# Longer distances between dependent VectorE operations, and an unrolled GpSimd program, in a graph layer on one core

### Which function is being tuned?

```python
# x [100000, 128] float32, src and dst [25000] int32 (dst sorted), W1 and W2 [128, 128] float32
deg = jnp.maximum(jax.ops.segment_sum(jnp.ones(dst.shape, jnp.float32), dst, num_segments=100000), 1.0)
norm = (deg ** -0.5)[:, None]
h = jnp.maximum(_layernorm(x, axis=-1), 0.0)
h_src, h_dst = h[src], h[dst]
msg = h_src @ W1 + h_src * h_dst @ W2
msg = msg * (norm[src] * norm[dst])
h_N = jax.ops.segment_sum(msg, dst, num_segments=100000) + h @ W1
g = jnp.where(h_N >= 0, h_N, 0.2 * h_N)
g = g / jnp.maximum(jnp.sqrt(jnp.sum(g * g, axis=1, keepdims=True)), 1e-12)
return x + g
```

### What was edited?

On VectorE, the product of a scan's result now follows a leaky operation instead of the scan itself; one leaky quarter moves behind two edge statistics; and the counts and degree operations of the step end are interleaved with single output rows, with the last one (now `norms_of`) split off. GpSimd's loop is written out for all 49 steps, indices are read from the table in place, both staging copies and their semaphores are gone, and the gathers lose their bounds check; the scatters keep theirs.

```diff
--- before.py
+++ after.py
@@ -147,8 +147,6 @@
         idx = sb("idx", [P, STEPS, 3, 2, 2], I32)
         idl = sb("idl", [P, Q, 2], I32)
         nd = sb("nd", [P, Q, 2])
-        stage = sb("stage", [P, XBUFS, 2 * TE], I32)
-        sstage = sb("sstage", [P, BUFS, TE], I32)
         lstage = sb("lstage", [P, 2, 2], I32)
 
         nf16 = sb("nf16", [Q, QW], BF16)
@@ -251,8 +249,6 @@
         out_stored = sems("out_stored")
         late_stored = sems("late_stored")
         scattered = sems("scattered")
-        staged = sem("staged")
-        sstaged = sem("sstaged")
         bn_done = sem("bn_done")
         edge_bn_done = sem("edge_bn_done")
         affine_ready = sem("affine_ready")
@@ -461,69 +457,54 @@
             pool.wait_ge(s_idx, 1)
             row_limit = pool.to_reg(N - 1)
 
-            def gather(to, rows, index, limit, done):
-                pool.indirect_dma_start(out=to, out_offset=None, in_=rows,
-                                        in_offset=bass.IndirectOffsetOnAxis(ap=index, axis=0),
-                                        bounds_check=limit, oob_is_err=False).then_inc(done, 16)
+            def gather(to, index, done):
+                pool.indirect_dma_start(out=to, out_offset=None, in_=x,
+                                        in_offset=bass.IndirectOffsetOnAxis(ap=index, axis=0)).then_inc(done, 16)
 
             def scatter(rows, index, done):
                 pool.indirect_dma_start(out=out, out_offset=bass.IndirectOffsetOnAxis(ap=index, axis=0),
                                         in_=rows, in_offset=None,
                                         bounds_check=row_limit, oob_is_err=False).then_inc(done, 16)
 
-            def stage_gather(s, d):
-
-                pool.tensor_copy(stage[:, s.buf(d, XBUFS), :],
-                                 idx[:, bass.ds(s(d), 1), 0:2, :, :].rearrange("p o a q h -> p (o a q h)")
-                                 ).then_inc(staged, 1)
-
-            def stage_scatter(s, d):
-                pool.tensor_copy(sstage[:, s.buf(d), :],
-                                 idx[:, bass.ds(s(d), 1), 2:3, :, :].rearrange("p o a q h -> p (o a q h)")
-                                 ).then_inc(sstaged, 1)
-
-            def gather_rows(s, i, d):
-
-                b = s.buf(d, XBUFS)
-                if has(i, d - XBUFS):
-                    pool.wait_ge(relu_done, s(d - XBUFS + 1))
-                    pool.wait_ge(f_done, s(d - XBUFS + 1))
-                after = d - XBUFS + 1
-                if has(i, after):
-                    used = s.buf(after, XBUFS)
-                    pool.wait_ge(xs_got[used], s.dma(after, TE, XBUFS))
-                    pool.wait_ge(xd_got[used], s.dma(after, TE, XBUFS))
-                pool.wait_ge(staged, s(d + 1))
-                if has(i, d + 1):
-                    stage_gather(s, d + 1)
+            def row_index(i, a, k):
+
+                return idx[:, i, a, k // 2, k % 2:k % 2 + 1]
+
+            def gather_rows(i):
+
+                s, b = Step(0, i), i % XBUFS
+                if i >= XBUFS:
+                    pool.wait_ge(relu_done, s(1 - XBUFS))
+                    pool.wait_ge(f_done, s(1 - XBUFS))
+                after = i - XBUFS + 1
+                if after >= 0:
+                    pool.wait_ge(xs_got[after % XBUFS], (after // XBUFS + 1) * 16 * TE)
+                    pool.wait_ge(xd_got[after % XBUFS], (after // XBUFS + 1) * 16 * TE)
                 for k in range(TE):
-                    gather(xs[:, b, k, :], x, stage[:, b, k:k + 1], row_limit, xs_got[b])
+                    gather(xs[:, b, k, :], row_index(i, 0, k), xs_got[b])
                 for k in range(TE):
-                    gather(xd[:, b, k, :], x, stage[:, b, TE + k:TE + k + 1], row_limit, xd_got[b])
-
-            stage_gather(Step(0, 0), 0)
-            stage_scatter(Step(0, 0), 0)
-            for i in range(AHEAD):
-                gather_rows(Step(0, i), i, 0)
-            def do(s, i):
-                if has(i, AHEAD):
-                    gather_rows(s, i, AHEAD)
-                if has(i, -3):
-                    b = s.buf(-3)
-                    pool.wait_ge(f_done, s(-2))
-
-                    pool.wait_ge(out_stored[b], s.dma(-3) + more(i, -3))
-                    if has(i, -4):
-                        pool.wait_ge(out_stored[s.buf(-4)], s.dma(-4))
-                    if has(i, -6):
-                        pool.wait_ge(scattered[s.buf(-6)], s.dma(-6, TE))
-                    pool.wait_ge(sstaged, s(-2))
-                    if has(i, -2):
-                        stage_scatter(s, -2)
-                    for k in range(TE):
-                        scatter(oe[:, b, k, :], sstage[:, b, k:k + 1], scattered[b])
-
-            steps(pool, do, STEPS + 2)
+                    gather(xd[:, b, k, :], row_index(i, 1, k), xd_got[b])
+
+            def scatter_rows(i):
+
+                b = i % BUFS
+                pool.wait_ge(f_done, i + 1)
+                pool.wait_ge(out_stored[b], (i // BUFS + 1) * 16 + more(i, 0))
+                if i >= 1:
+                    pool.wait_ge(out_stored[(i - 1) % BUFS], ((i - 1) // BUFS + 1) * 16)
+                if i >= 3:
+                    pool.wait_ge(scattered[(i - 3) % BUFS], ((i - 3) // BUFS + 1) * 16 * TE)
+                for k in range(TE):
+                    scatter(oe[:, b, k, :], row_index(i, 2, k), scattered[b])
+
+            for i in range(STEPS + 3):
+                if i == 0:
+                    for early in range(AHEAD):
+                        gather_rows(early)
+                if i + AHEAD < STEPS:
+                    gather_rows(i + AHEAD)
+                if i >= 3:
+                    scatter_rows(i - 3)
             for b in range(BUFS):
                 n = len(range(b, STEPS, BUFS))
                 pool.wait_ge(scattered[b], 16 * TE * n)
@@ -760,6 +741,9 @@
                 dve.wait_ge(cnt_done, s(d) * 2 + 2)
                 dve.scalar_tensor_tensor(deg[:], cnt[:], 1.0, pe_x[:, 2 * RW:2 * RW + TE], ALU.max, ALU.add
                                          ).then_inc(dg_chain, 1)
+
+            def norms_of(s, d):
+
                 dve.wait_ge(dg_chain, s(d + 1))
                 dve.tensor_tensor(spread[:, s.buf(d, 2), 0:TE], deg[:], ndf[:, bass.ds(s(d) * TE, TE)], ALU.mult
                                   ).then_inc(dg_done, 1)
@@ -781,10 +765,12 @@
                 for k in range(2):
                     count_one(Step(0, 0), 0, half, k)
             degrees(Step(0, 0), 0)
+            norms_of(Step(0, 0), 0)
             for half in range(2):
                 for k in range(2):
                     count_one(Step(0, 0), 1, half, k)
             degrees(Step(0, 0), 1)
+            norms_of(Step(0, 0), 1)
 
             def row_pair(s, d, at, rows):
 
@@ -869,13 +855,11 @@
                     dve.tensor_tensor_scan(agg[:, h, :], same[:, b, :], pe_s[:], start, ALU.mult, ALU.add
                                            ).then_inc(scan_done, 1)
                 if has(i, -1):
-                    hh = s.buf(-1, 2)
+                    dve.wait_ge(u_evac, s() * NQ)
+                    leaky_quarter(s, 0)
                     dve.wait_ge(scan_done, s())
                     dve.wait_ge(hdt_done, s())
-                    dve.tensor_tensor(prod[:, hh, :], agg[:, hh, :], hdt[:, hh, :], ALU.mult).then_inc(prod_done, 1)
-                    dve.wait_ge(u_evac, s() * NQ)
-                if has(i, -1):
-                    leaky_quarter(s, 0)
+                    dve.tensor_tensor(prod[:, h, :], agg[:, h, :], hdt[:, h, :], ALU.mult).then_inc(prod_done, 1)
                 if has(i, 1):
                     stats_edges(s, 1, 0)
                 if has(i, 2):
@@ -886,12 +870,12 @@
                     stats_edges(s, 1, 1)
                 if has(i, 2):
                     count_one(s, 2, 0, 1)
+                if has(i, 1):
+                    stats_edges(s, 1, 2)
+                if has(i, 1):
+                    stats_edges(s, 1, 3)
                 if has(i, -1):
                     leaky_quarter(s, 2)
-                if has(i, 1):
-                    stats_edges(s, 1, 2)
-                if has(i, 1):
-                    stats_edges(s, 1, 3)
                 if has(i, -2):
 
                     dve.wait_ge(ss_done, s(-1))
@@ -946,15 +930,21 @@
                 if has(i, 1):
                     stats_guard(s, 1)
                 if has(i, -2):
-                    out_dense(s, 8, 10)
+                    out_dense(s, 8, 9)
                 if has(i, 2):
                     count_one(s, 2, 1, 0)
                 if has(i, -2):
-                    out_dense(s, 10, 12)
+                    out_dense(s, 9, 10)
                 if has(i, 2):
                     count_one(s, 2, 1, 1)
+                if has(i, -2):
+                    out_dense(s, 10, 11)
                 if has(i, 2):
                     degrees(s, 2)
+                if has(i, -2):
+                    out_dense(s, 11, 12)
+                if has(i, 2):
```

(5 more changed lines are left out.)

### What did one profiled run look like?

One profiled execution on the slowest core, in us unless ns is written; L12 is line 12 of the kernel. 1 busy time (PEld: TensorE's weight loads), 2 busy tenths in 40 slices (PEclk: granted clock), 3 DMA queues, 4 the chain that ended last, 5 costly groups with the idle time before them and its releaser, 6 DMA issues.

```text
span 876.1 us, 21749 instructions
## 1 busy us (share of the span) xinstructions
PE 694.5 (79%) x6300; PEld 670.2 (76%) x6300; DVE 809.6 (92%) x2589; ACT 801.2 (91%) x3190; POOL 644.2 (74%) x694
## 2 busy tenths in 40 slices
PE   1399887888888888888897888888888888888820
PEld 1298887887888888878887887878888888888720
DVE  6778999999999999999899999999999999999970
ACT  0379999999999999999899999999999999999960
POOL 1777778777777777777877777777777777772562
PEclk9999999999999999999899999999999999999955
DMA  2911665665665765755754665765765756755432
GB/s 59 332 52 49 220 244 164 223 235 173 232 230 183 245 215 188 249 207 193 257 196 175 227 245 181 243 224 187 243 217 195 255 201 204 257 175 164 155 143 60
DMA packets 68807, 172.92 MB, mean 197 GB/s; under 512 B 14385, under 2 KB 34516, under 8 KB 62436
## 3 DMA queue, kind: packets, MB, share of 16 engines
q1 hardware_dynamic: 49870, 135.41, 45.0%
q0 software_dynamic: 18816, 36.08, 12.4%
HBM read 96.89 MB, written 77.04 MB: 199 GB/s over the span
## 4 chain that ended last, share of the span: by engine, by line
ACT 73%; issue 10%; DVE 10%; PE 4%; POOL 0%; SPq 0%; DMA 0%; ACTq 0%; DVEq 0%; POOLq 0%
ACT junk L1010 23%; ACT hd L1002 9%; ACT ct L994 8%; ACT junk L1037 7%; ACT hs L1002 6%; ACT ybuf L1059 6%; ACT ybuf L998 5%; ACT ge L980 4%; ACT msg L1065 2%; DVE bst L791 2%; ACT hdt L1018 2%; ACT dd L1049 2%; DVE xo L836 2%; PE pt L1144 1%; DVE ybuf L842 1%
## 5 line engine op out<-in xcount | busy, mean ns | idle before, releaser
L1010 ACT ACTIVATE junk<-ybuf 128x128 bf16<-128x128 f32 x784 | 310.5, 651 | 0.0
L1010 ACT ACTIVATION_READ_ACCUMULATOR junk<-ybuf 128x1 f32 x784 | 280.3, 542 | 0.0
L1144 PE MATMUL pt<-nident,bst 128*128 128x128 f32 x1568 | 273.3, 278 | 0.8 <-issue 0.8
L1141 PE MATMUL pt<-ident,xin 128*128 128x128 f32 x784 | 218.5, 279 | 66.8 <-DVE bst L791 63.8
L470 POOL DMA_INDIRECT out<-oe,sstage x196 | 209.2, 1067 | 57.2 <-issue 52.7
L1144 PEld LDWEIGHTS pt<-nident,bst 128*128 128x128 f32 x1568 | 243.2, 195 | 0.9 <-issue 0.9
L465 POOL DMA_INDIRECT xd<-in_x,stage x196 | 199.5, 1018 | 59.8 <-issue 59.8
L1154 PE MATMUL pu<-w,ct 128*128 128x128 f32 x1568 | 207.9, 281 | 44.5 <-ACT ct L994 44.5
L465 POOL DMA_INDIRECT xs<-in_x,stage x196 | 203.2, 1037 | 53.3 <-issue 53.3
L1154 PEld LDWEIGHTS pu<-w,ct 128*128 128x128 f32 x1568 | 186.9, 192 | 53.0 <-ACT ct L994 53.0
L994 ACT ACTIVATE ct<-pt 128x512 f32<-128x512 f32 x196 | 182.5, 931 | 4.7 <-PE pt L1144 4.7
(11 more groups left out here) (141 smaller groups left out, 1314.0 us busy)
## 6 DMA issues: line engine op xcount, KB each, us to landing
xin<-in_x SPq DMA_DIRECT2D x96, 512.0 KB, 4.6
out<-xo SPq DMA_DIRECT2D x48, 1024.0 KB
srow<-src_rows SPq DMA_DIRECT2D x49, 256.0 KB, 6.3
edge_rows<-oe SPq DMA_DIRECT2D x49, 256.0 KB, 9.1
same<-same_segment SPq DMA_DIRECT2D x49, 128.0 KB
xs<-in_x,stage POOLq DMA_INDIRECT x196
xd<-in_x,stage POOLq DMA_INDIRECT x196, 2.6
out<-oe,sstage POOLq DMA_INDIRECT x196
```

The costliest lines, as they stand in the source:

```text
L1010: act.activation(junk[:, t, :], ybuf[:, b, t * D:(t + 1) * D], ACT.Square, accum_out=ss[:, b, t:t + 1])
L1141: pe.matmul(pt[:, q % 2, f], xin[:, s.buf(), col * D:(col + 1) * D], ident[:], is_transpose=True, start=True, stop=False)
L1144: last = pe.matmul(pt[:, q % 2, f], mean[:, s.buf(0, 2), col:col + 1].to_broadcast([P, D]), nident[:], start=False, stop=True)
```

### How long did it take before?

| what | value |
|---|---|
| time, median of 3 runs | 878.08 us |
| the profiled execution | 877.8 us, span 876.1 us, granted clock 0.973 |
| VectorE (DVE) busy | 809.6 us, 92% of the span |
| ScalarE (ACT) busy | 801.2 us, 91% |
| TensorE (PE) busy | 694.5 us, 79% |
| GpSimd (POOL) busy | 644.2 us, 74% |
| chain that ended last | ACT 73%, issue 10%, DVE 10%, PE 4% |

### Faster or slower?

Run time went up by 0.84%.

The changed kernel takes 886.85 us in the median of 19 runs, beside 878.28 us for the kernel before on the same chip. The ratio is 1.0084, with a 95% interval of 1.0062 to 1.0106: slower by 0.8%. Ratios here compare means, and this one leaves out the two slow runs (891.32 and 893.41 us); the two medians alone would give 1.0098. The runs also spread more, from 877.4 to 893.4 us, where those of before lie between 877.2 and 879.3 us. The profiled execution took 886.95 us, with a span of 885.3 us.

A forecast was written before the change was run, and what follows sets the result against it. The prediction took ScalarE's own work to bound the steady part, with no gain there. About 1.2 us at the end and perhaps 0.4 us at the loop's turn gave 878.1 - 1.6 = 876.5 us, range 872.0 to 878.8 us.

The forecast's parts named there:

- ScalarE bounds the steady part, at 16.24 us a step: In the steady part, ScalarE's own work sets the pace: the 41 steady steps keep 16.24 us each, unchanged.
- VectorE's step becomes about 0.5 us shorter and it waits for ScalarE instead: On VectorE, separating some four dependent pairs, about 0.2 us each, shortens its step by about 0.5 us, mostly hidden behind ScalarE.
- GpSimd runs ahead of what VectorE asks of it both ways, so this is off the path: On GpSimd, dropping both copies saves up to about 0.5 us a step, without effect on the kernel's time.
- The rival that I named: GpSimd's written-out program and VectorE's new order delay a scatter or product TensorE needs: 0.1 us in 49 steps, 883 us; slower 0.12.
- The end and the turn of the loop give back 1.6 us: Two or three VectorE-paced steps at the end give about 1.2 us in all, the loop's turn perhaps 0.4 us.

### Why was the prediction wrong?

I forecast 876.5 us (872.0 to 878.8). It came out at 886.85 us, ratio 1.0084 (1.0062 to 1.0106).

**The main cause.** The change put a leaky operation (VectorE applies the slope to other rows) between VectorE's scan and the product that reads the scan, and so closed the short idle gap after the scan (from 0.04 us idle to an overlap of 0.08 us). GpSimd's indirect gathers and scatters take 0.94 to 0.99 us undisturbed. Those that start at the scan's end now wait there through the leaky operation and the product and take 2.05 to 2.14 us. GpSimd's step grew from 16.36 to 16.99 us in the mean, and its lag behind VectorE (from a step's last dense rows to its first scatter) from 28 to 47 us. Then VectorE waited for scatters to land: 8 waits, 11.0 us, in a profile that is 9.2 us longer. With only the product put back behind the scan the changed kernel took 878.15 us (ratio 1.0001). With the new order kept and the gap restored by one extra wait it took 877.65 us (0.9995). The same move made in the kernel before cost 17.4 us (895.60 us, 1.0210).

**"ScalarE bounds the steady part, at 16.24 us a step": right for 29 steps.** By the starts of its scaled copy of ybuf the changed kernel ran at 16.20 us a step until 554.7 us, and 20.0 us once where the loop turns. It was then 1.0 us ahead of the kernel before. VectorE's first wait for a scatter, 2.46 us, ends at 555.75 us, and that step took 19.8 us. Three later steps took 17.5, 19.0 and 17.4 us, and the four cost 8.8 us together.

**"VectorE's step becomes about 0.5 us shorter and it waits for ScalarE instead": right.** In the changed kernel VectorE waits 0.56 us for ScalarE in each of 42 steps, 23.4 us in all, beside 3.1 us before.

**"GpSimd runs ahead of what VectorE asks of it both ways, so this is off the path": the step that failed.** It was true of the kernel before only. There GpSimd took 16.36 us a step in the mean and VectorE 16.33 us, and GpSimd worked from 20 to 780 us without a wait, so nothing in its step was free to take up longer operations. All it had was a stock of about 15 us of lag (from 32 us to the 47 us at which VectorE has to wait), and about 0.4 us a step for 40 steps uses that up. The prediction compared neither GpSimd's time for a step with VectorE's nor its lag with the buffers. It counted what GpSimd no longer does and gave its indirect operations no longer time beside the new order of VectorE. The first is worth 0.28 us a step (16.08 us with only GpSimd's new program), the second costs 0.91 us (16.99 us with both).

The account of the whole time: over steps 0 to 40 GpSimd took (16.99 - 16.36) x 40 = 25 us more than before. About 17 us of that went into the lag, which grew by 18.5 us where it grew by 1.3 us before, and the other 8 us into VectorE's own mean step, 16.53 us in place of 16.33 us. Those 8 us are most of the loss, and they fell in the long steps. In three of these steps TensorE also ran at the lower level of its clock (granted 0.50) for 6.8, 3.5 and 6.8 us. Before the first of these it had been busy for only 1.41 of the 5 us from 555 us on. In the whole trace ScalarE waited 13.5 us to copy TensorE's transposed rows (pt), beside 4.7 us before. How much of the 8.8 us is the clock and how much the wait itself was not separated. With one scatter of each step left out, the long gathers stayed (26 of 2.0 us or more), VectorE never waited for a scatter, and the kernel took 877.55 us.

**The rival that I named** was a scatter or product delayed by GpSimd's written-out program and VectorE's new order, which TensorE waits for, with 0.1 us in each of 49 steps, 883 us, and a chance of 0.12 for slower. Half of it came: VectorE's new order did delay scatters. The written-out program did not: with it alone, and VectorE as before, the kernel took 878.42 us (1.0002). It even helps, since VectorE's new order with GpSimd's old program took 919.73 us (1.0484). And the time was lost in four steps, by VectorE waiting for scatters, not by a little in each.

**"The end and the turn of the loop give back 1.6 us": not seen in the time.** With the product back behind the scan, where VectorE keeps its other moves and nothing is lost to GpSimd, the ratio is 1.0001 (0.9991 to 1.0010), which excludes a gain of more than about 0.8 us. From the scan of step 44 to that of step 48 that kernel needs 58.48 us and the kernel before 58.88 us: 0.4 us in place of 1.2 us. At the turn it needs 21.3 us, and the kernel before 20.3 us.

**The mechanism, beside the Trainium skill.** The traces show beside which VectorE operations GpSimd is held up. A stretched operation ends about 0.85 us after the last of a run of them: after ye, when the scan has started, or after the product. Those it waits for (the output sum xo, the leaky operation on edge rows ye, the leaky operation on dense rows, the product) each read two inputs from SBUF, the leaky ones the same tile twice, while the scan reads one of its two tensors from PSUM. The indirect operations take their indices from a tile in SBUF. The Trainium skill, "SBUF — State Buffer", section "Who interferes with whom", says that "A DVE instruction with two SBUF inputs contends with a GpSimd instruction that reads SBUF", through a shared read interface. This trace agrees, with 2.04 us against 0.94 us, if the reading of the indices is what makes the indirect operation such an instruction. The runs show the waiting and what ends it, not the interface, nor which of GpSimd's accesses waits.

**Left open.** The other moves (deg and spread further apart, a leaky quarter behind two statistics) account for the rest of what VectorE's new order costs with the old GpSimd program, 41.5 - 17.4 = 24 us. None of them was run alone; a gather of 2.22 us through spread (the product of the degree operation's result), xo and ye points to the closed gap ahead of spread. Nor do I know why an operation got in between the leaky operation and the product in the kernel before with that one move (about 1.47 us, 15 of 15) and not in the changed kernel (2.05 us or more, 25 of 25) from the same place. GpSimd's mean step also stays near ScalarE's 16.2 us in several kernels, though single steps take 15.5 us; what holds it there was not looked into. The spread of the changed kernel, from 877.4 us up, fits a rhythm in which it depends on where GpSimd's operations fall, but that is not shown: only one of its executions has a trace.

### What carries over to other kernels?

A short idle gap on VectorE between long operations with two SBUF inputs can be what lets GpSimd's indirect DMA operations through. Before closing such gaps, compare the length of GpSimd's operations at that place in the step, and its time per step with the step of the engine that bounds the kernel. An engine that never waits has no room that can be counted on, whatever its busy share says (GpSimd's was 74%). Follow its lag over the steps: a loss per step stays invisible until the buffers between the engines are used up. If VectorE isn't the bound, shortening it may buy nothing, as here, and a wait that keeps it idle for 0.11 us a step can be worth 9 us.

### What did the runs show of the hardware?

- A GpSimd indirect operation that takes 0.94 to 0.98 us elsewhere took up to 2.14 us beside the leaky operation and the product without a gap, and 2.22 us beside spread, xo and ye. An idle time of 0.11 us on VectorE behind the scan was enough for 0.94 us, and 0.04 us was enough in the kernel before (0.98 to 1.00 us, 37 operations). The 1.27 us scan didn't hold it up.
- Without the bounds check a gather took 0.94 to 0.97 us where it had taken about 1.00 us with it. The 0.30 us between two of them stayed.
- With the same new order on VectorE, the kernel lost nothing with one scatter less in each step (877.55 us), 8.6 us with the full change and 41 us with the old GpSimd program. GpSimd's mean step was 15.89, 16.99 and 17.56 us in these three.
- One wait of 2.46 us on VectorE cost 3.6 us of the kernel's time: TensorE ran out of work behind it, its granted clock was 0.50 from 559.0 to 565.8 us, and ScalarE waited for it.
